# An AdaLN transformer layer: entry transfers and modulation, second routing and last low-rank tiles reordered

### What is the reference?

```python
x = L0_attn_x                                      # (16, 256, 256), float32
mod = (silu(c) @ wmod).reshape(16, 6, 1, -1)
sa, ca, ga, sb, cb, gb = six rows of mod           # ga, gb: magnitude at least 0.25
h = layernorm(x) * (1 + ca) + sa
x = x + ga * attention(h, w_qkv, w_o)              # 16 heads of 128, softmax over 256 keys
h = layernorm(x) * (1 + cb) + sb
# ffn: 8 experts share W1, W2, W3; each has low-rank parts of rank 32; the best two are used
logits = h @ Wg.T
rw, sel = top_k(softmax(logits), 2); rw = rw / rw.sum()
for k in range(2):
    e = sel[:, k]
    x1 = h @ W1.T + (mask_e * (h @ A1)) @ B1
    x3 = h @ W3.T + (mask_e * (h @ A3)) @ B3
    x2 = silu(x1) * x3
    out += (x2 @ W2.T + (mask_e * (x2 @ A2)) @ B2) * rw[:, k]
x = x + gb * out
```

### What was edited?

The change consists of these parts. At the entry mod_first is issued from ScalarE's queue behind c; head 0's v/o half and the transfers behind it are issued when x has landed; the fourth token tile is turned behind the first modulation; VectorE copies the first modulation, and the making of h_hi and h_lo goes by k and batch; fewer warm-up products are run. In the routing the tanh of the gap is turned once, and ScalarE makes both weights (0.5 + 0.5 t and 0.5 - 0.5 t) while copying them. Of the two late chunks that VectorE split (in tiles 2 and 3), it keeps the first; GpSimd splits the second in tile 2. At the end, the low products of tiles 4, 5 and 6 of the last batch come first, and their wide products follow. Two tiles' order is changed elsewhere.

```diff
-VECTOR_CHUNKS = AFTER_IN_TILE[2]
+VECTOR_CHUNKS, POOL_AFTER_H_LO = AFTER_STEPS[1:2], AFTER_STEPS[2:3]
-ROUTE = 16
+ROUTE = 14
...
+        last_both = sb("v_hi2_last", [P, S], F32R), sb("v_lo2_last", [P, S], F32R)
+        def v_places_of(b, f, k):
+
+            if (b, f, k) == (NB - 1, FT - 1, 2):
+                return last_both
+            return v_hi[k][(f + b) % 2], v_lo[k][(f + b) % 2]
...
                 if n == 0:
                     sp.dma_start(raw[0][:, 0:QK], heads[0, :, 0:QK]).then_inc(first_qk_loaded, 16)
+                    sp.wait_ge(x_loaded[1], 16)
                     sp.dma_start(raw[0][:, QK:CHUNK], heads[0, :, QK:CHUNK]).then_inc(raw_loaded[0], 16)
...
-            sp.dma_start(w_first[:], mod_first).then_inc(mod_first_loaded, 16)
             load_chunk(0)
...
-                for t in range(NB * QT):
+                for t in tiles:
...
-                    if t == 1:
-                        warm_up(2)
...
-                for b in range(NB):
-                    for k in range(KT):
-                        pe.wait_ge(h_lo_ready, k + 1)
+                for k in (1, 0):
+                    for b in range(NB):
+                        pe.wait_ge(h_lo_ready[k], b + 1)
...
             def turn_weights(q):
                 pe.wait_ge(maskT_ready, 2 * q + 2)
-                pe.wait_ge(route, ROUTE * (q + 1))
-                for k in range(2):
-                    for t in range(QT):
-                        last = nc.tensor.transpose(ps_p[:, k * S + t * P:k * S + (t + 1) * P], weight[:, t, k:k + 1].broadcast_to([P, P]), ident[:])
+                pe.wait_ge(tanh_ready, q + 1)
+                for t in range(QT):
+                    last = nc.tensor.transpose(ps_p[:, t * P:(t + 1) * P], tanh_gap[:, t:t + 1].broadcast_to([P, P]), ident[:])
...
+                if (b, f) == (NB - 1, FT - 3):
+                    last.then_inc(last_low_ready, 1)
...
-            turn_tokens()
+            turn_tokens(range(NB * QT - 1))
             pe.wait_ge(silu_ready_c, 1)
             pe.wait_ge(mod_first_loaded, 16)
             first_modulation()
-            warm_up(7)
+            turn_tokens(range(NB * QT - 1, NB * QT))
+            warm_up(3)
...
                     up_first(b, 0)
-                    down(b - 1, FT - 1)
+                    down_low(b - 1, FT - 1)
                     up_first(b, 1)
+                    down_wide(b - 1, FT - 1)
...
-                up_first(b, 2)
-                up_lora(b, 1, 1)
+                if before:
+                    up_first(b, 2)
+                    up_lora(b, 1, 1)
+                else:
+                    up_lora(b, 1, 1)
+                    up_first(b, 2)
...
-                down(b, 4)
+                if after:
+                    down(b, 4)
                 up_lora(b, 6, 1)
...
-            down_low(NB - 1, FT - 2)
-            down_low(NB - 1, FT - 1)
-            down_wide(NB - 1, FT - 2)
-            down_wide(NB - 1, FT - 1)
+            for f in range(FT - 3, FT):
+                down_low(NB - 1, f)
+            for f in range(FT - 3, FT):
+                down_wide(NB - 1, f)
             lora_down(NB - 1)
...
-                nc.scalar.copy(weightT[q][:].rearrange("p k s -> p (k s)"), ps_p[:]).then_inc(weightT_ready, 1)
+                for k, sign in enumerate((0.5, -0.5)):
+                    last = nc.scalar.activation(weightT[q][:, k, :], ps_p[:, 0:S], ACT.Copy, scale=sign, bias=0.5)
+                last.then_inc(weightT_ready, 1)
...
             act.dma_start(c_chan_sb[:], c_chan).then_inc(c_chan_loaded, 16)
+            act.dma_start(w_first[:], mod_first).then_inc(mod_first_loaded, 16)
...
-            act.wait_ge(mod_ready, 1)
-            rows = [ps_v[:, n * KT * P:(n + 1) * KT * P].rearrange("p (k c) -> p k c", k=KT)[:, :, 0:NB] for n in range(2)]
-            nc.scalar.copy(modT[:, SA], rows[SA]).then_inc(mod_copied, 1)
-            nc.scalar.activation(modT[:, CA], rows[CA], ACT.Copy, bias=1.0).then_inc(mod_copied, 1)
-            act.wait_ge(mod_copied, 2)
-
             modulate(0, h_hi_by_k, h_hi_ready)
-            act.wait_ge(h_hi_ready[1], 1)
-            modulate(1, xnT, h32_ready)
             split_hi(("vo", 0))
+            modulate(0, xnT, h32_ready)
...
-            modulate(1, h_hi_by_k, h_hi_ready)
-            dve.wait_ge(h_hi_ready[0], 1)
-            modulate(0, xnT, h32_ready)
-            split_h_lo(0)
-            split_h_lo(1)
+            copy_first_modulation()
+            for b in range(NB):
+                modulate(1, b, h_hi_by_k, h_hi_ready)
+            for b in range(NB):
+                modulate(1, b, xnT, h32_ready)
+                split_h_lo(1, b)
+            for b in range(NB):
+                split_h_lo(0, b)
...
-                    if after and f == 4:
-                        weights(q)
...
                     if after and f == 2:
-                        for piece in VECTOR_PIECES[:2]:
+                        for piece in VECTOR_PIECES:
                             split_weights_lo(piece)
                     if after and f == 3:
                         routing(q, range(3, 12))
                         spread_choices(q)
-                        for piece in VECTOR_PIECES[2:]:
-                            split_weights_lo(piece)
...
                     if after and f == 2:
                         split_h2_lo(q)
+                        for piece in ffn_pieces(POOL_AFTER_H_LO):
+                            split_lo(piece)
```

More of the change, by code:

```diff
@@ L261, in layer_kernel @@
         table_probe = sb("table_probe", [P, QT])
-        gap, tanh_gap, weight = sb("gap", [P, QT]), sb("tanh_gap", [P, QT]), sb("weight", [P, QT, 2])
+        gap, tanh_gap = sb("gap", [P, QT]), sb("tanh_gap", [P, QT])
         chosen = start.sb("chosen_by_rank", [P, QT, 2, ER], BF16)
@@ L308, in layer_kernel @@
         xn_ready, xnT_ready = sem("xn_ready"), sem("xnT_ready")
-        h_hi_ready, h_lo_ready = [sem(f"h_hi_ready{k}") for k in range(KT)], sem("h_lo_ready")
+        h_hi_ready, h_lo_ready = [sem(f"h_hi_ready{k}") for k in range(KT)], [sem(f"h_lo_ready{k}") for k in range(KT)]
         h32_ready = [sem(f"h32_ready{k}") for k in range(KT)]
@@ L336, in layer_kernel @@
         v_lo_ready = [sem(f"v_lo_ready{k}") for k in range(3)]
-        down_ready = sem("down_ready")
+        down_ready, last_low_ready = sem("down_ready"), sem("down_low_of_last_free_ready")
         a2_ready, a2_masked, a2_added = sem("a2_ready"), sem("a2_masked"), sem("a2_added")
@@ L415, in load_chunk @@
                 elif SLOT[n] >= RAW:
-                    sp.wait_ge(*((xnT_ready, NB * QT), (h_lo_ready, KT), (mod_ready, 1))[SLOT[n] - RAW])
+                    sp.wait_ge(*((xnT_ready, NB * QT), (h_lo_ready[0], NB), (mod_ready, 1))[SLOT[n] - RAW])
                 kind, c = CHUNKS[n]
@@ L468, in first_modulation, with turn_tokens @@
                 last.then_inc(mod_ready, 1)
-            def turn_tokens():
+            def turn_tokens(tiles):
                 pe.wait_ge(ident_ready, 1)
-                for t in range(NB * QT):
+                for t in tiles:
                     pe.wait_ge(xn_ready, t + 1)
@@ L488, in project_first @@
                     for k in (1, 0):
-                        if part is qk_hi:
-                            pe.wait_ge(h_hi_ready[k], 1)
                         for b in range(NB):
+                            if part is qk_hi:
+                                pe.wait_ge(h_hi_ready[k], b + 1)
                             for t in range(2):
@@ L494, in project_first @@
                                                  start=(k == 1 and t == 0 and part is qk_hi), stop=False, skip_group_check=True)
-                for b in range(NB):
-                    for k in range(KT):
-                        pe.wait_ge(h_lo_ready, k + 1)
+                for k in (1, 0):
+                    for b in range(NB):
+                        pe.wait_ge(h_lo_ready[k], b + 1)
                         for t in range(2):
                             last = nc.tensor.matmul(pair_bank(0, b)[:, t], qk_hi[:, 0, w[t * KT + k]], h_lo[:, k, b * S:(b + 1) * S],
-                                                    start=False, stop=(k == KT - 1), skip_group_check=True)
-                    last.then_inc(proj_ready, 1)
+                                                    start=False, stop=(k == 0), skip_group_check=True)
+                        if k == 0:
+                            last.then_inc(proj_ready, 1)
             def project(i, those=None):
@@ L600, in turn_masks @@
             def turn_masks(q):
-                pe.wait_ge(route, ROUTE * q + ROUTE - 2)
+                pe.wait_ge(route, ROUTE * (q + 1))
                 for k in range(2):
@@ L685, in down_low @@
                     at_least(pe, a2_added, ET * b)
-                i = (f + b) % 2
                 for k in range(2):
                     pe.wait_ge(v_lo_ready[k], FT * b + f + 1)
+                    hi, lo = v_places_of(b, f, k)
```

(43 more changed lines are left out.)

### What does the profiler show before the change?

The page is one execution under the profiler, slowest core; times in us unless marked ns, Lnnn a source line. Parts: engine busy times, 40 slices in busy tenths (PEclk is TensorE's granted clock), DMA queues, the critical chain, the costliest instruction groups (busy, mean ns, idle before and its releaser), DMA issues.

```text
span 253.8 us, 5375 instructions; the slowest of 8 cores (251.7 to 253.8 us)
## 1 busy us (share of the span) xinstructions
PE 244.6 (96%) x1950; PEld 237.9 (94%) x1950; DVE 176.6 (70%) x395; ACT 148.4 (58%) x395; POOL 136.7 (54%) x148
## 2 busy tenths in 40 slices
PE   7999999999999999999999999996999999999994
PEld 7999999999999999999999999996999899999993
DVE  3457787777977778878977877889656675333374
ACT  2276898888887766866585682944255332222231
POOL 2345589988885624624445349648457833333320
PEclk9999999999999999999999999999899999999999
DMA  7999243264550000220200002024000001000001
GB/s 157 270 309 335 93 126 128 83 198 136 153 179 3 0 1 3 83 86 0 85 0 3 1 0 85 1 85 154 11 3 0 3 0 43 3 0 4 1 0 44
DMA packets 5787, 18.19 MB, mean 72 GB/s; under 512 B 896, under 2 KB 1408, under 8 KB 5632
## 3 DMA queue, kind: packets, MB, share of 16 engines
q1 hardware_dynamic: 5616, 17.84, 22.2%
q10 hardware_dynamic: 144, 0.00, 0.0%
HBM read 17.31 MB, written 0.52 MB: 70 GB/s over the span
## 4 chain that ended last, share of the span: by engine, by line
PE 69%; issue 9%; POOL 9%; DVE 7%; DMA 3%; ACT 1%; SPq 0%; POOLq 0%; DVEq 0%
PE ps_s L138 4%; PE ps_s L140 4%; PE ps_o L138 4%; PE ps_s L139 4%; PE ps_q L138 4%; PE ps_q L140 4%; PE ps_q L139 4%; PE ps_o L140 4%; PE ps_o L139 4%; PE ps_v L138 4%; PE ps_k L138 4%; PE ps_k L140 4%; PE ps_k L139 4%; DMA raw_chunk<-heads 3%; PE ps_v L140 3%
## 5 line engine op out<-in xcount | busy, mean ns | idle before, releaser
L1423 POOL TENSOR_TENSOR wsum_lo<-wsum,wsum_hi 128x256 fp32r<-128x256 f32 (+1 forms) x24 | 22.2, 927 | 38.3 <-ACT wsum_hi L883 38.3
L1095 DVE TENSOR_REDUCE negmax<-ps_s 128x2 f32<-128x512 f32 x32 | 21.9, 688 | 15.6 <-PE ps_s L140 15.4
L1446 POOL TENSOR_TENSOR first_weighted<-glu,weightT 128x256 f32<-128x256 f32 x14 | 10.5, 753 | 31.9 <-DVE glu L1228 31.9
L1414 POOL TENSOR_TENSOR qk_lo<-raw_chunk,qk_hi 128x512 fp32r<-128x512 f32 x16 | 20.7, 1296 | 10.7 <-ACT qk_hi L843 10.7
L883 ACT CAST wsum_hi<-wsum 128x256 fp32r<-128x256 f32 (+1 forms) x24 | 11.5, 478 | 23.1 <-DVE wsum L1110 23.0
L866 ACT ACTIVATE probs<-ps_s,negmax 128x256 f32<-128x256 f32 x48 | 22.5, 473 | 3.5 <-DVE negmax L1095 3.5
L1414 POOL TENSOR_TENSOR vo_lo<-raw_chunk,vo_hi 128x512 fp32r<-128x512 f32 x16 | 20.7, 1294 | 5.0 <-ACT vo_hi L843 5.0
L138 PE MATMUL ps_o<-values_hi,vo_hi 128*128 128x256 f32 x64 | 18.4, 287 | 0.3 <-POOL values_lo L1427 0.3
L138 PE MATMUL ps_s<-pair_hi 128*128 128x256 f32 x64 | 18.4, 287 | 0.0
L927 ACT CAST v_hi<-second_weighted 128x256 fp32r<-128x256 f32 x14 | 5.7, 406 | 21.7 <-POOL second_weighted L1446 20.4
L140 PE MATMUL ps_s<-pair_hi,pair_lo 128*128 128x256 f32 x64 | 18.1, 283 | 0.0
(11 more groups left out here) (291 smaller groups left out, 1020.4 us busy)
## 6 DMA issues: line engine op xcount, KB each, us to landing
raw_chunk<-heads SPq DMA_DIRECT2D x15, 512.0 KB, 5.7
raw_chunk<-ffn SPq DMA_DIRECT2D x12, 512.0 KB, 3.9
mod_rest_sb<-mod_rest SPq DMA_DIRECT2D x1, 1024.0 KB, 11.8
x_sb<-x_tok SPq DMA_DIRECT2D x2, 256.0 KB, 3.5
mod_first_sb<-mod_first SPq DMA_DIRECT2D x1, 512.0 KB, 6.8
raw_chunk<-heads SPq DMA_DIRECT2D x2, 256.0 KB, 8.7
x2T<-x_chan SPq DMA_DIRECT2D x1, 512.0 KB, 14.0
yT<-y_out SPq DMA_DIRECT2D x4, 128.0 KB, 1.8
```

The source lines that it names most:

```text
L1095: nc.vector.tensor_reduce(negmax[:, j * QT:(j + 1) * QT], ps_s[j][:].rearrange("p (q s) -> p q s", q=QT), AX.X, ALU.max, negate=True).then ...
L1414: nc.gpsimd.tensor_tensor(lo, source, hi.bitcast(F32), ALU.subtract).then_inc(w_lo_ready, 1)
L1423: nc.gpsimd.tensor_tensor(wsum_lo[:, columns(i)], flat[:, columns(i)], wsum_hi[:, columns(i)].bitcast(F32), ALU.subtract).then_inc(wsum_lo ...
L1446: nc.gpsimd.tensor_tensor(target[:], glu[k][:], weightT[b][:, k, :], ALU.mult).then_inc(weighted[k], 1)
```

### What were the times without the change?

| | |
|---|---|
| median of 3 runs | 257.04 us |
| profiled execution | 255.64 us, span of its slowest core (core 1) 253.8 us |
| spans of the 8 cores | 251.7 to 253.8 us; cores 1, 3 and 6 with a mean granted clock of 0.993, the others 1.000 |
| TensorE busy | 244.6 us (96%) |
| VectorE, ScalarE, GpSimd busy | 176.6 us (70%), 148.4 us (58%), 136.7 us (54%) |
| second routing, ScalarE tanh_gap L900 | starts at 171.30, 0.20 us |
| second routing, VectorE late_lo L1222 | two, start at 170.97, 2.37 us |
| second routing, VectorE weight L1194 | two, start at 175.34, 0.22 us |
| mod_first, issue to landing | 6.8 us |
| head chunks in two halves (256 KB), issue to landing | 8.7 us (median) |
| mod_rest (1024 KB), issue to landing | 11.8 us |

### What was expected?

TensorE, busy 96% of the span, was taken as the bound. Savings of 2.1 + 1.6 + 1.3 + 1.0 = 6.0 us on the slowest core, less 0.5 us given back, led to 251.5 us, range 249.9 to 253.8.

### Faster or slower?

Slower: a run takes 0.67% more time than it did.

The changed kernel is slower. Its median is 258.44 us against 256.44 us for the kernel before (20 runs each, same chip and time), a ratio of 1.0067 with a 95% interval of 1.0053 to 1.0082. The profiled execution took 257.82 us, with spans of 252.1 to 256.0 us on the eight cores.

The account below looks back on a forecast made before the run.

Parts of the forecast that it names:

- the entry would start 1.3 us earlier because mod_first lands earlier: Entry: modulation starts near 8.2 instead of 8.80 us, h_hi near 10.6 instead of 11.55; scores start 1.3 us earlier.
- No fall of the clock: Behind the second routing: without TensorE's pause the slowest core's granted clock stays up, -1.6 us, with less certainty.
- without the pause's aftermath: Behind the second routing: a comparison core stayed at clock 1.00, while the slowest ran 4 us at 0.70 and 0.50.
- The 2.1 us wait for the routing weights: Second routing: turning the tanh itself and moving one chunk's splits to GpSimd removes TensorE's wait, -2.1 us.
- GpSimd's extra work: Part of the slower case: GpSimd, with two more splits, delays the weighted products; that whole case gives 258.0 us.
- The end: Last tiles: tile 4's wide products, moved behind the last low products, cover waits of 0.7 and 0.5 us, -1.0 us.
- The late transfers as the way to a slower kernel: Entry: delayed v/o half and mod_rest land 3 to 4 us late, holding up TensorE; 258.0 us, 3% chance of slower.
- The prediction's rival: Strongest slower case: late delayed transfers, GpSimd delaying weighted products, clock falling again; 258.0 us, 3% chance of slower.

### Why was the prediction wrong?

The forecast was 251.5 us, clearly faster; the kernel is 0.67% slower.

- **The step that failed: the entry would start 1.3 us earlier because mod_first lands earlier.** The sum priced what mod_first gains from an earlier issue and left out what x loses. There was no gain: issued 0.47 us earlier, mod_first landed at a mean of 8.20 us over the cores, against 8.04 before. And there was a loss: issued from ScalarE's queue at 1.17 us, while x (two transfers of 256 KB issued from 0.74 us) is still under way, mod_first's 512 KB compete with x. x's second half was worked on from 7.2 to 8.7 us on the eight cores instead of 5.2 to 6.2, and h_hi began at 12.3 to 16.2 us instead of 11.0 to 12.0. **This is the main cause of the measured outcome**: with this one issue put back on SyncE's queue and all else of the change kept, the kernel took 253.7 us against 255.9 us before (ratio 0.9921); with this issue alone moved in the old kernel, it took 259.7 us against 255.9 (ratio 1.0135). Even with x in time the rest of the new entry is worth less than the 1.3 us: with the issue put back, the first scores came at a mean of 17.5 us over the cores, against 18.0 before. In the Trainium skill, "DMA: Bandwidth & Descriptors", section "Issuing engines are not separate DMA queues", transfers issued from different engines are said to run on the same DMA engines and to interleave. By that, a second queue makes mod_first a rival of x. The traces agree: on one core of the old kernel with mod_first moved, x's first half was there at 3.87 us, as early as before, and the second half 4.3 us later, while mod_first issued at 1.64 us from x's own queue did not hold x up. With mod_first issued from ScalarE's queue only at 3.9 to 5.0 us, x's second half was worked on from 4.8 to 5.9 us on six of eight cores.
- **No fall of the clock (-1.6 us).** The clock did not fall behind the routing any more, on any core: there the reason was right, and so was the size (about 1.5 us). But the comparison with a core "without the pause's aftermath" was weak: all eight cores had the 2.1 us wait before, and five of them kept 1.00 all the same. And the clock fell at the entry, where TensorE stood 4.3 us in two waits on the slowest core; it was granted 0.50 and 0.65 for the four microseconds behind, and the first modulation took 3.28 us instead of 1.95. The number of cores hit in the profiled execution, three of eight, is the same. With 24 instead of 16 warm-up products the entry kept its clock on seven cores, but two of these lost it at 26 to 32 us behind a wait of 1.1 and 1.5 us, and the time stayed (258.0 us).
- **The 2.1 us wait for the routing weights.** It went as forecast, but a wait of 0.7 us for the choices (VectorE's chosen_by_rank) took its place, so this term measured 1.4 us. Three more new waits, ahead of the routing, took another 1.0 us that the sum did not have: 0.4 us for values_lo, 0.2 us for a_lo and 0.4 us for xn. They were not taken apart; they stayed with mod_first's issue put back, and with the splits put back as well. The wait for the choices is GpSimd's doing: its two added splits ran for 3.15 us beside VectorE, and two v_lo of 0.41 us each took 1.5 us each, so the routing started late. With the two splits given back to VectorE, and mod_first back on SyncE's queue, both v_lo took 0.41 us and the wait for the choices was gone; with mod_first back alone they still took 1.5 us and the wait was 0.7 us. The prediction named GpSimd's extra work, but as a delay of GpSimd's own products, not of VectorE. In the Trainium skill, "SBUF — State Buffer", section "SBUF: two separate sides", a VectorE instruction with two inputs in SBUF and a GpSimd instruction that reads SBUF contend for one pair of ports, which one of them holds for its whole instruction. The trace agrees with it: GpSimd's two splits end at 166.69 and 168.12 us, and the two v_lo at 166.97 and 168.40, each 0.28 us behind.
- **The end (-1.0 us).** Mis-sized: about 0.1 us. The prediction placed two waits at the end, 0.7 and 0.5 us. In the trace of before only the first is there; the second, for v_lo, stands at 199 us on core 1 (lines below) and stayed as it was (0.46 us on core 0 before and after). At the end itself the wait for a_lo went. But TensorE then reached the last tile's low products sooner and waited 0.56 us for their v_lo, which comes through VectorE and ScalarE. From the turn of the weights to the end core 0 took 251.7 - 175.24 = 76.5 us before and 252.1 - 175.74 = 76.4 after.

```profile
199.10 0.39 PE L138 MATMUL ps_v<-v_hi,late_hi 128*128 128x256 f32 x1 [0.47 <-DVE v_lo L1233]
...
249.15 0.38 PE L138 MATMUL ps_v<-a_hi,late_hi 128*128 128x256 f32 x1 [0.70 <-DVE a_lo L1260]
```

- **The late transfers as the way to a slower kernel.** The prediction's rival had transfers that land late, but named those the change holds back until x is there (head 0's v/o half, mod_rest). Without the wait that holds them back the time was 258.2 us (ratio 1.0086), no better than with it. The transfer that was late was x itself. The rival was not empty, though: only kernels with that wait show ScalarE standing for a head chunk at 16 to 32 us (up to 1.4 us in the changed kernel, 2.5 us with more warm-up products), and the two cores that lost their clock at 26 to 32 us did so behind such a stand.

The sum as it was: in the profiled executions, the slowest core's first scores came at 22.5 us instead of 18.1 (+4.4 us), and from there to the end it took 233.5 instead of 235.7 us (-2.2 us: about 1.5 of the clock behind the routing, as the five cores of before that kept it took a mean of 234.3 us, and 0.7 of the rest). That makes +2.2 us, and the measured medians differ by 2.0 us. Of the 4.4 us at the entry, 3.8 are the later start of the first modulation (12.61 instead of 8.80 us), 1.3 its longer time at half the clock (3.28 instead of 1.95 us), and the reordered steps behind it gave back 0.7.

### What carries over to other kernels?

When a transfer is moved to another queue to make it earlier, list what is in flight at that moment and ask which of it is needed first: here 512 KB, issued 0.5 us earlier from a second queue, landed no earlier themselves and delayed the tensor that everything waits for by 2.4 us on average. Price a removed wait only after following the engines that got the work; GpSimd's work can be VectorE's delay. And where a pause costs the clock, look for the other pauses of the kernel before counting the clock as won.

### What was not expected of the hardware?

- How late x's second half lands differs between the cores of one execution: 7.2 to 8.7 us with mod_first beside it, and even with mod_first back on SyncE's queue one core had 6.97 us where the others had 4.88 to 6.08. The slowest core sets the time, so the spread costs as much as the mean.
- TensorE's clock fell behind pauses of 1.1 and 1.5 us (two cores, at 26 to 32 us) with 24 warm-up products, and did not on some cores that paused 2.1 us in the routing: five of eight kept 1.00 before the change. With mod_first's issue and the two splits of GpSimd put back it fell on one core at 22 to 28 us (0.91, 0.50, 0.73), where TensorE was busy for 1.86 us of the 2 us from 22 us on. The same 2.1 us pause cost three cores about 1.5 us and five nothing, and nothing read in these traces tells which.
- In the entry, too, GpSimd's qk_lo (1.25 us) stretched VectorE's normalisation of two tiles from 0.73 to 1.66 us. In the kernel before the two never met: that normalisation was over by 9.03 us on every core, and qk_lo began at 10.41 us or later.
